# One f32 attention-and-experts kernel: new orders for slot loads, first-stage products and the last head

### What is the reference?

```python
# B, S, D, H = 2, 2048, 512, 16; HD = 32; E = 8 experts, top 2; F_E = 256
xn = layernorm(x)                                   # per token
q, k, v = heads(xn @ Wq + bq), heads(xn @ Wk + bk), heads(xn @ Wv + bv)
scores = q @ k.T / sqrt(HD) + alibi_bias            # causal
ctx = softmax(where(causal, scores, -max)) @ v      # 32 (batch, head) pairs
attn = ctx @ Wo + bo
logits = (norm_w * xn * rsqrt(mean(xn * xn) + eps)) @ router_w.T
share = top-2 of softmax(logits), summing to 1
y = sum over the two experts of share * (silu(xn @ gate_w[e]) * (xn @ up_w[e])) @ down_w[e] * 4
out = x + attn + y
```

### Which lines change?

- The slot loads of head n+2 are issued behind the third O of head n (its second sums) and not at its start; gate and up weights come as a 32nd part with each head and not as an eighth every third head. Wo, the spread matrix and the first half of the weight sums are loaded one half head sooner.
- The first stage and attention share one block. TensorE waits for the first stage's buffers by name; the exponential's table is asked for at the end of the first stage.
- The router's product is turned round: its matrix, padded with zeros to 128 columns, is the stationary operand and 512 tokens are the moving one (8 products a chunk in place of 32), and four transposes bring the rows back. They stand ahead of the v tiles.
- The first x chunk comes in four loads, its four transposes have banks of their own, and the split of Wv on GpSimd waits until the second chunk is normalised.
- The first head's maxima begin four tiles sooner (one beside each k tile of chunk 6), are folded beside the second v tile of the last chunk, and are placed ahead of the last v tiles' stores. The first head's slot is loaded a chunk sooner, between tile stores.
- The last head has an order of its own, 15 whole units (before 5), no D units, the tokens' placing at one or two steps a score unit, and Wo split on ScalarE (high) and GpSimd (low).

```diff
@@ -150,14 +152,56 @@
 
 ATTEND = attend_order()
 
-FREE_TURNS = [i for i, (kind, u, back) in enumerate(ATTEND) if kind == "M" and "O" in [a[0] for a in ATTEND[:i]]]
...
+
...
+
+    waiting = {k: [(k, u, 1) for u in range(n)] for k, n in (("V", 0), ("L", 0), ("O", 0))}
+    for kind, u, back in ATTEND:
+        if back:
+            waiting[kind].append((kind, u, 1))
+    waiting["V"] += [("V", u, 0) for u in range(NS)]
+    waiting["L"] += [("L", u, 0) for u in range(NS) if LAST_KIND[u] == "P"]
+    waiting["O"] += [("O", u, 0) for u in range(S // CH)]
+    due = [2] + [u + LAST_LAG + 3 for u in LAST_UNIT]
+    order, late = [], BACK["V"]
+    for u in range(NS + LAST_LAG + 4):
+        if u < NS:
+            order.append(("S", u, 0))
+        while waiting["L"] and (waiting["L"][0][2] or waiting["L"][0][1] < u):
+            order.append(waiting["L"].pop(0))
+        if u >= NS:
+            order += waiting["L"]
+            waiting["L"] = []
+
+        for _ in range(2):
+            if waiting["V"] and (waiting["V"][0][2] or waiting["V"][0][1] <= u - LAST_LAG):
+                order.append(waiting["V"].pop(0))
+        if waiting["O"] and due[0] <= u:
+            order.append(waiting["O"].pop(0))
+            due.pop(0)
+    assert not any(waiting.values())
+    return order
+
+
+LAST_ATTEND = last_order()
 LOOPS = (NH - 2) // HEADS_RING
 assert LOOPS * HEADS_RING == NH - 2
 
 
+def is_last(n):
+    return isinstance(n, int) and n == NH - 1
+
+
+def kinds(n):
+    return LAST_KIND if is_last(n) else KIND
+
...
-    return KIND.count(KIND[u]) * h + KIND[:u + 1].count(KIND[u])
+    return KIND.count(kinds(h)[u]) * h + kinds(h)[:u + 1].count(kinds(h)[u])
 
 
 def bank_before(u):
@@ -194,6 +238,11 @@
             ((k_st, 0, k_hi), (q_st, 0, q_hi), (k_st, HD, k_hi), (q_st, HD, q_lo), (k_st, 2 * HD, k_lo), (q_st, 2 * HD, q_hi))]
     return rows + [(k_st[ROW_BIAS:ROW_BIAS + 2, :].bitcast(F32),
                     t["bias_d"][:, bass.ds(n % H, 1), :].rearrange("r a n -> (r a) n"))]
+
+
+def values_load(t, n, r):
...
                 m_rows_ready, m_placed = sem(early, "m_rows_ready"), sem(early, "m_placed")
                 qk_stored = [sem(early, f"qk_stored{p}") for p in range(QK_RING)]
                 v_stored = [sem(early, f"v_stored{p}") for p in range(2)]
-                project(nc, sb, ps, sem, locals())
+
+                block = early.enter_context(nc.Block())
+                used = project(nc, sb, ps, sem, locals())
                 attend(nc, sb, ps, sem, locals())
             lists = sb(held, "lists", [P, NMT, 2], I32)
             w_hi = sb(held, "gu_hi", [P, E, KD, 2 * F], F32R)
@@ -329,7 +380,8 @@
...
 
-    beside = ((0,) * 2 * G + (3, 3, 3, 2), (0, 3, 3, 3, 2) + (3,) * 6 + (0,))
+    beside = ((0,) * G + (1,) * G + (3,) * TPC, (1, 3, 3, 3, 2, 3, 3, 3, 3, 0, 0, 0))
+    FIRST_ALONE = sum(beside[0][:2 * G])
     assert sum(map(sum, beside)) == NM
     ends = list(itertools.accumulate(itertools.chain(*beside)))
     units = [range(end - n, end) for end, n in zip(ends, itertools.chain(*beside))]
...
+        logit_rows = at("logit_rows", t["v_at"], [P, CH], F32)
         al = at("al", t["v_at"] + 4 * CH, [H * S // CH, 2, CH], F32R)
         w_lo = sb(ctx, "w_lo", [P, 3, KD, D], F32R)
         rw_raw = sb(ctx, "rw_raw", [P, KD, E], F32)
         nw_col = sb(ctx, "nw_col", [P, KD], F32)
-        rw = sb(ctx, "rw", [P, KD, 2 * E], F32R)
+        rw = sb(ctx, "rw", [P, KD, P], F32R)
         b_col = sb(ctx, "b_col", [P, 2, G], F32)
         v_raw = sb(ctx, "v_raw", [P, TPC, D], F32)
         stats = sb(ctx, "stats", [P, TPC, 6], F32)
...
-            return (mp, xt[:, 0], xt[:, 1])[m % FIRST_BANKS]
+            assert FIRST_ALONE == 4
+            return mp if m < FIRST_ALONE else (xt[:, 0], xt[:, 1], mp)[(m - FIRST_ALONE) % FIRST_BANKS]
 
 
         small_loaded = sem(ctx, "small_loaded")
@@ -391,6 +445,7 @@
         w_hi_done = sem(ctx, "w_hi_done")
         w_split = sem(ctx, "w_split")
         rw_ready = sem(ctx, "rw_ready")
+        x_first = [sem(ctx, f"x_first{j}") for j in range(TPC)]
         x_loaded = [sem(ctx, f"x_loaded{p}") for p in range(2)]
         ve_ready = sem(ctx, "ve_ready")
         sd_ready = sem(ctx, "sd_ready")
...
+        block = t["block"]
+
+        def turned_x(k, first=False):
+
+            return (xt[:, 0], xt[:, 1], mp[:, :], pr[:, :])[k] if first else xt[:, k % 2]
 
         def x_rows(c):
             return x[bass.ds(c * CH, CH), :].rearrange("(j p) d -> p j d", p=P)
@@ -428,7 +489,8 @@
                 sp.dma_start(w_from[w][:, :, :], t[("Wq", "Wk", "Wv")[w]].rearrange("(k p) n -> p k n", p=P)
                              ).then_inc(w_raw_loaded[w], 16)
 
-            sp.dma_start(xs[0][:, :, :], x_rows(0)).then_inc(x_loaded[0], 16)
+            for j in range(TPC):
+                sp.dma_start(xs[0][:, j], x[j * P:(j + 1) * P, :]).then_inc(x_first[j], 16)
             sp.dma_start(consts[:, :, :], t["cst"].rearrange("p (a n) -> p a n", a=5)).then_inc(consts_loaded, 16)
             load_weight(0)
             for dst, src in ((b_col[:, 0], t["bq"]),
@@ -459,14 +521,13 @@
 
...
                     sp.wait_ge(qk_stored[p], 32 + 32 * 2 * G // QK_RING * (NCH // B))
-                *rows, bias = slot_loads(t, n, r)
...
                 sp.wait_ge(k_ones, r + 1)
-                sp.dma_start(*bias).then_inc(st_loaded[r], 16)
-
-            def chunk(c, par, load, last=False):
+                for dst, src in slot_loads(t, n, r):
+                    sp.dma_start(dst, src).then_inc(st_loaded[r], 16)
+                    yield
+
+            def chunk(c, par, load, last=False, slot=()):
 
                 sp.wait_ge(xn_ready, TPC * (c + 1))
                 sp.dma_start(t["xn_d"][bass.ds(c * CH, CH), :].rearrange("(j p) d -> p j d", p=P),
@@ -486,29 +547,27 @@
                         sp.wait_ge(xn_stored[par], 16 * (c // 2 + 1))
                         sp.dma_start(xs[par][:, :, :], x_rows(c + 2)).then_inc(x_loaded[par], 16)
 
-                    if last and g == 0:
-
-                        load_slot(1, 1)
-
+
+                    if slot and g:
+                        next(slot, None)
+
+                if last:
+
+                    for p in range(2):
+                        sp.wait_ge(v_stored[p], 16 + 16 * NCH // B // 2)
+                    sp.dma_start(*values_load(t, 0, 0)).then_inc(t["v_loaded"][0], 16)
+                    sp.wait_ge(q_ones, 1)
+                    sp.wait_ge(m_rows_ready, 1)
+                    for dst, src in maxima_places(t, 0):
+                        sp.dma_start(dst, src).then_inc(m_placed, 16)
                 step = TPC // 2 if last else TPC
                 for j in range(0, TPC, step):
                     sp.wait_ge(v_low_ready, TPC + TPC * c + j + step)
                     store_values(c, par, j, step)
 
-            with nc.sync.Fori(0, NCH // 2 - 1) as i:
-                chunk(2 * i, 0, True)
-                chunk(2 * i + 1, 1, True)
-            sp.wait_ge(al_ready, 1)
-            for part in range(2):
-                sp.dma_start(t["bias_d"][part].rearrange("h (a n) -> (h a) n", n=CH), al[:, part].bitcast(F32)).then_inc(al_stored, 16)
-            load_slot(0, 0)
-            chunk(NCH - 2, 0, False)
-            chunk(NCH - 1, 1, False, last=True)
-            sp.wait_ge(q_ones, 1)
-            sp.wait_ge(m_rows_ready, 1)
-            for dst, src in maxima_places(t, 0):
-                sp.dma_start(dst, src).then_inc(m_placed, 16)
-
+            for c in range(NCH):
+                slot = load_slot(0, 0) if c == NCH - 3 else load_slot(1, 1) if c == NCH - 1 else ()
+                chunk(c, c % 2, c < NCH - 2, last=c == NCH - 1, slot=slot)
 
             sp.wait_ge(small_loaded, 16 * N_SMALL)
             for p in range(2):
@@ -522,12 +581,19 @@
                                         ALU.subtract).then_inc(w_split, 1)
 
             pool.wait_ge(xn_ready, TPC)
-            for w in range(3):
-                w_low(w)
+            w_low(0)
+            w_low(1)
+
+            pool.wait_ge(xn_ready, 2 * TPC)
+            w_low(2)
             pool.wait_ge(al_loaded, 16)
             nc.gpsimd.tensor_copy(al[:, 0], al_raw[:, :]).then_inc(al_hi_ready, 1)
             pool.wait_ge(al_hi_ready, 1)
             nc.gpsimd.tensor_tensor(al[:, 1], al_raw[:, :], al[:, 0].bitcast(F32), ALU.subtract).then_inc(al_ready, 1)
+            pool.wait_ge(al_ready, 1)
+            for part in range(2):
+                nc.gpsimd.dma_start(t["bias_d"][part].rearrange("h (a n) -> (h a) n", n=CH), al[:, part].bitcast(F32)
+                                    ).then_inc(al_stored, 16)
...
                 nc.scalar.activation(rsd[:, :], ms[:, :], ACT.Sqrt).then_inc(rsd_ready, 1)
 
-            def x_high(c, par, k):
+            def x_high(c, par, k, first=False):
                 act.wait_ge(xt_ready, KD * c + k + 1)
-                nc.scalar.activation(x_hi[par][:, k], xt[:, k % 2], ACT.Copy).then_inc(xh_ready, 1)
```

(228 more changed lines are left out.)

48 lines of the change are left out of this document (34 added, 14 removed).

### Where does the old version spend its time?

One profiled execution on the slowest core, in us unless ns is written; L12 is line 12 of the kernel. 1 busy time (PEld: TensorE's weight loads), 2 busy tenths in 40 slices (PEclk: granted clock), 3 DMA queues, 4 the chain that ended last, 5 costly groups with the idle time before them and its releaser, 6 DMA issues. The chain is left out here.

```text
span 2050.0 us, 39396 instructions
## 1 busy us (share of the span) xinstructions
PE 1928.7 (94%) x8812; PEld 1447.4 (71%) x8813; DVE 1528.5 (75%) x3463; ACT 1402.3 (68%) x2746; POOL 1376.0 (67%) x1199
## 2 busy tenths in 40 slices
PE   5999999899999999999999999999978989999996
PEld 4888878666676766667666676766745767788874
DVE  6445445788898888888888888888986866666663
ACT  3323321689899898999989999898964325555553
POOL 4121112688888888888888888888967725666664
PEclk9999998899999999999999999999988999999998
DMA  6657766533242422423324242332214775666654
GB/s 220 217 194 267 258 218 195 143 94 86 71 104 54 103 73 75 101 74 89 86 64 113 54 121 54 75 81 54 56 42 150 222 257 89 108 111 106 109 103 71
DMA packets 118489, 243.96 MB, mean 119 GB/s; under 512 B 15920, under 2 KB 52656, under 8 KB 112144
## 3 DMA queue, kind: packets, MB, share of 16 engines
q1 hardware_dynamic: 100464, 206.09, 34.6%
q0 software_dynamic: 17984, 37.38, 10.5%
HBM read 139.28 MB, written 104.21 MB: 119 GB/s over the span
## 5 line engine op out<-in xcount | busy, mean ns | idle before, releaser
L1061 POOL TENSOR_TENSOR probs_lo<-probs,probs_hi 128x512 fp32r<-128x512 f32 x800 | 1010.6, 1292 | 172.2 <-ACT probs L1092 171.8
L1091 ACT ACTIVATE probs_hi<-s_ps 128x512 fp32r<-128x512 f32 x928 | 597.8, 644 | 94.6 <-DVE s_ps L1155 89.0
L1092 ACT ACTIVATE probs<-s_ps 128x512 f32<-128x512 f32 x960 | 595.6, 651 | 0.2 <-DVE s_ps L1155 0.2
L1134 DVE TENSOR_REDUCE m_part<-m_ps 128x1 f32<-128x512 f32 x744 | 490.8, 684 | 11.1 <-PE m_ps L1369 5.6
L1385 PE MATMUL s_ps<-q_st,k_st 100*128 100x512 f32 (+3 forms) x880 | 324.8, 410 | 30.5 <-ACT probs L1092 16.6
L1369 PE MATMUL m_ps<-k_st,q_st 98*128 98x512 f32 (+2 forms) x840 | 281.9, 377 | 0.0
L1403 PE MATMUL o_ps<-probs_hi,v_split 128*96 128x512 f32 (+3 forms) x748 | 280.0, 384 | 1.0 <-POOL probs_lo L1061 0.5
L1404 PE MATMUL o_ps<-probs_lo,v_split 128*96 128x512 f32 (+3 forms) x748 | 270.8, 365 | 0.0
L1131 DVE CUSTOM_DVE_ANT_0 m_ps<-m_ps,mask_row 128x128 f32<-128x128 f32 x496 | 241.7, 497 | 19.2 <-PE m_ps L1369 12.8
L1385 PEld LDWEIGHTS s_ps<-q_st,k_st 100*128 100x128 f32 x880 | 159.8, 191 | 123.9 <-ACT probs L1092 54.4
L545 POOL TENSOR_TENSOR v_rows<-v_raw,v_rows 128x512 fp32r<-128x512 f32 x32 | 41.1, 1285 | 268.4 <-ACT v_rows L601 268.4
(11 more groups left out here) (211 smaller groups left out, 3829.2 us busy)
## 6 DMA issues: line engine op xcount, KB each, us to landing
v_d<-v_rows SPq DMA_DIRECT2D x7, 3072.0 KB, 9.3
v_split<-v_d SPq DMA_DIRECT2D x22, 768.0 KB, 8.2
k_st<-k_hi_d SPq DMA_DIRECT2D x44, 256.0 KB
q_st<-q_hi_d SPq DMA_DIRECT2D x44, 256.0 KB
xs<-in_x SPq DMA_DIRECT2D x8, 1024.0 KB, 6.8
xn_d<-xs SPq DMA_DIRECT2D x8, 1024.0 KB, 11.4
q_hi_d<-qk_hi SPq DMA_DIRECT2D x32, 256.0 KB, 7.3
q_lo_d<-qk_lo SPq DMA_DIRECT2D x32, 256.0 KB, 7.6
```

The lines of the kernel that those rows point to most:

```text
L1061: nc.gpsimd.tensor_tensor(*low_operands(u), ALU.subtract).then_inc(lo_ready_pool, 1)
L1091: nc.scalar.activation(probs_hi[:, P_SLOT[u]], scores, ACT.Exp, scale=SCALE)
L1092: nc.scalar.activation(scores if KIND[u] == "Q" else probs[:, P_SLOT[u]], scores, ACT.Exp, scale=SCALE).then_inc(p_ready, 1)
L1134: V.tensor_reduce(top, scores, AX.X, ALU.max).then_inc(m_taken, 1)
```

### What were the times without the change?

| what | us |
|---|---|
| median of 3 runs (2048.54 to 2052.06) | 2050.75 |
| the profiled execution's own time / its span | 2051.87 / 2050.0 |
| PE, DVE, ACT, POOL busy over the span | 1928.7, 1528.5, 1402.3, 1376.0 |
| 0 to 345 us, mean granted PE clock by the hundred: 0 to 100, 100 to 200, 200 to 300, then 300 to 345 | 0.91, 0.98, 0.97, 0.85 |
| 800 to 1400 us (heads in the loop): PE busy / ACT busy / granted clock | 585.0 of 600 / 545.1 / 1.00 |
| two placements of maxima in the loop, one head apart, start on the DMA queue at | 917.6 and 953.4 |
| in that head, the eight slot loads are issued from / to; third store of sums | 928.4 to 932.1; 941.4 |
| third store of sums to the next placement | 12.0 |
| share of the 16 DMA engines busy from 930 to 939, in threes of us | 1.07, 1.01, 0.94 |
| last head: placement of its maxima / last store of its sums | 1496.6 / 1556.0 |
| last head, POOL low part of one unit / split of a 128x2048 weight on POOL (first stage) | 1.29 / 4.6 |
| last head, PE: a pair of 512-column products (high, low) / one whole unit | 0.47 / about 0.86 |
| last head, DVE: placing's scans, 1518.2 to 1523.8 / conversions of Wo and its spread matrix, 1524.4 to 1529.2 | 5.6 / 4.8 |

### What was predicted before the run?

TensorE was taken as the bound nearly everywhere, busy 585 of 600 us in the loop of heads. Gains of 10 + 9 + 8 + 8 + 16 = 51 us gave 2000 us, with a range of 1982 to 2020.

### Did it help?

Change in run time: -2.7%.

The changed kernel takes 1995.38 us (median of 4 runs, 1990.77 to 2000.28), against 2051.22 for the kernel before (4 runs). The ratio is 0.973, 95% interval 0.9705 to 0.9755: 55.8 us less. The profiled execution spans 1993.3 us, against 2050.0.

A forecast was written before the change was run, and what follows sets the result against it.

The forecast's parts named there:

- The router's narrow products, 10 us from their length: First stage, router: a block of 32 narrow products falls from 3.5 to 2.2 us; eight chunks give 10 us.
- The clock behind them, 9 us: First stage: wide products keep the clock at 2.4 GHz, regaining 9 of roughly 20 us lost in mean clocks.
- The start, 8 us: Second chunk: TensorE's 9.8 us wait shrinks with GpSimd's Wv split and fills moved and an earlier start; 8 us.
- The handover, 8 us: First stage to attention: the 8.0 us wait for first maxima, low clock around it, shrinks by folding two tiles sooner.
- The loop, 0 us: Loop of heads: later slot loads just fit before the next placement; earlier store helps ScalarE a little; 0 us.
- the other danger: Loop, strongest opposite case: loads and gate weights delay each placement; 30 heads wait 2.5 us each, 75 us back, 2075 us.
- The last head, 16 us: Last head, 59.4 us from placement to last store: all four engines should need about 35 to 38; 16 us taken.
- The fifteen whole units: Last head: whole units add ten times 0.4 us on TensorE but take six low parts off GpSimd.

### Why was the prediction right in the sum and wrong in two of its terms?

The forecast was 2000 us, 51 below the kernel before; 1995.4 was measured, 56 below. The main cause of the outcome is in the first stage and at the handover to attention, which end 42 us sooner: about 24 us of that come from turning the router's product round, which shortens its blocks (10) and keeps the clock up behind them (14), 12 from the start and 8 from the handover. The next is the loop of heads, 14 us shorter, which the forecast had at nothing, and the last head, for which it had 16 us, gave 3. Those two misses all but cancel, by luck, so the sum looks better than its terms.

**The router's narrow products, 10 us from their length: right.** A block of 32 products of 16 columns took 3.5 us; eight of 512 columns with four transposes take about 2.2. Eight chunks make 10.4 us.

**The clock behind them, 9 us: right in kind, too small.** Before the change the granted clock fell to the lower level in or behind five of the eight router blocks: it was 0.54 from 70 to 75 us. TensorE had been busy up to there, but in the block with products of 16 columns. These falls cost about 14 us before the change; after it, no window of 20 us from 20 to 320 us is below 1.00. With only the narrow router put back, the first maxima came 29 us later and the kernel took 26 us more; about 15 us of it are clock in or behind the blocks and 10 the blocks' own length, and the rest of the 29 stands behind waits that are not the router's. So the turned router is the largest single cause in this change. The forecast had taken less than half of the 20 us that it read from the mean clocks as lost.

**The start, 8 us: too small.** The second chunk's wait fell from 9.8 to 2.2 us, the first chunk starts its products 2.5 us sooner (16.3 for 18.9), and about 1.8 us of low clock behind the wait went away: 12 us. The reason given was right. Before, VectorE's short steps ended when GpSimd's instruction beside them ended: one of 128x4 elements took 3.26 us, up to 36.65, and GpSimd's fill ended at 36.62. VectorE's and GpSimd's timelines before the change:

```profile
33.39 3.26 DVE L648 TENSOR_SCALAR newton<-newton 128x4 f32<-128x4 f32 x1
...
36.88 4.81 DVE L666 TENSOR_SCALAR xs<-xs,mv,rstd 128x512 f32<-128x512 f32 x4
```

```profile
33.08 3.54 POOL L532 MEMSET v_rows<- 128x2048 f32 x2
36.68 1.80 POOL L536 MEMSET k_st<- 32x2048 f32 x1
38.43 2.08 POOL L537 MEMSET q_st<- 32x2048 f32 x1
```

With GpSimd's split and fills put early again, four normalising steps took 9.3 us in place of 1.9, TensorE waited 15 us, and the kernel took 15 us more. The Trainium skill (SBUF — State Buffer, section Who interferes with whom) says that the two engines share a pair of ports, taken as an exclusive lock for a whole instruction, and that VectorE's copies, casts and tensor_scalar can need it. By that rule, the traces agree: these steps were tensor_scalar, and their ends coincide.

**The handover, 8 us: right in size, its reason covers less than half.** The gap between the last product of the first stage and the first score unit went from 9.2 us to 1.3, 7.9 less. The forecast's reason was that the maxima are folded two tiles sooner: they come 3.4 us sooner relative to the stage's end. The other 4.5 us are in the placing: from the maxima in rows to the first score unit it took 7.9 us and takes 3.4. They are now sent ahead of the last value stores, and there is no end of a block between; no run tells these two apart.

These four readings, of the router, its clock, the start and the handover, make 44 us, and the landmarks show 42; the difference no run takes apart.

**The loop, 0 us: wrong, it gave 13.9.** The step that failed was "the earlier store of the last sums helps ScalarE a little: 0 us". In the kernel before, the slot loads at a head's start stood in the queue ahead of the store of the previous head's last sums (968.5 us, behind eight loads from 964.5), and ScalarE could not copy the next sums to that buffer before it had landed: 18.0 us of waits in 25 heads, 0.7 us a head. ScalarE is busy 91% of the loop (819 of 900 us), and TensorE waits for it in turn; those waits fell from 20.0 to 11.9 us in the same stretch. With the loads moved back, the waits were 18.4 us and the thirty heads took 19.3 us longer. The gain was not even over the heads: 29 of them became 18.0 us shorter together, 0.62 us each, so that most of the wait was worth its time, and the second head became 4.1 us longer. There the other danger showed, that loads reach into the placement of the next maxima. Its placement was issued at 366.7 us, behind nine slot and value loads from 355.5 to 359.9; TensorE waited 2.1 us for it and then had the lower clock (0.50 from 371 to 376 us). With the loads moved back that wait did not come. In the later heads they just fitted, as forecast: heads fell to 35.5 us.

**The last head, 16 us: wrong, it gave 3.1 (61.8 to 58.7 us).** The step that failed was the sum of busy times, "all four engines should then need about 35 to 38 us". From the maxima to the last product with v, 55.2 us, VectorE was busy 37.6 us, ScalarE 36.4 and GpSimd 34.8, but TensorE 45.3, at a mean clock of 0.91, and it stood idle for another 9.9 us. So TensorE's own time was taken too short, and the waits that the chain through VectorE makes were put at nothing. The tokens' placing, some forty short dependent steps, stands in VectorE's line ahead of the score masks; ScalarE waits for a mask, TensorE for ScalarE. With the placing behind the head, the last product came 7.5 us sooner: TensorE stood idle for 6.2 us and was busy for 41.5, at a mean clock of 0.96. Even so it was busy for longer than the forecast had for the whole head.

Some of the placing's steps also stand still for GpSimd: beside the 4.5 us split of Wo, a cast of 128x64 elements took 3.8 us, and ScalarE waited 4.2 us for the mask behind it, in its timeline after the change:

```profile
1478.49 0.60 ACT L1197 ACTIVATE probs<-s_ps 128x512 f32<-128x512 f32 x1 [4.16 <-DVE s_ps L1266]
```

With the split behind the head, the cast took 0.18 us and the head 54.9. Eight scans took 3.8 us beside GpSimd's work and 1.1 alone. The fifteen whole units did what the forecast said of them: with five, the head took 65.0 us.

**The output stage and experts** took 492.2 us before and 494.7 after, for the same code; in six more kernels that leave it alone they took 487.9 to 494.5. No cause is claimed.

### What carries over to other kernels?

Read the granted clock behind each kind of TensorE work, and not only behind waits: a block of 3.5 us of products with 16 moving columns cost up to 3.4 us more in low clock here, and the same product with the operands exchanged cost none. Look at what stands in a DMA queue ahead of a small store that frees a buffer; a wait of 0.7 us a turn on an engine that is busy nine tenths was worth 0.62 us of the turn here. When loads are moved later, look at the first turns too, where they can run into the next thing that is waited for. Where short dependent steps on VectorE share its line with masks or drains, a sum of busy times is no forecast: put GpSimd's long instructions where VectorE has none of them, follow the chain, and take TensorE's own sum at the clock that it will have.

### What did the runs show of the hardware that was not expected?

- TensorE's clock fell to the lower level with TensorE busy 5.00 of 5 us in the window and the windows around it (0.54 from 90 to 95 us with the narrow router). It can fall inside the block: in the kernel before, the products of 16 columns start 0.11 us apart up to 70.3 us and 0.21 apart from there. And it doesn't fall for every narrow block: five of eight had a fall, in the kernel before and with the narrow router put back; none of the windows from 100 to 140 us before fell, though a block ran at 109.5.
- GpSimd's fills (MEMSET, which reads nothing) hold VectorE's tensor_scalar steps too: 9.34 us for four beside them, 1.91 alone.
- VectorE's scan of two inputs in SBUF is held by GpSimd's subtractions: eight took 5.6 us before the change, 3.8 after it and 1.1 alone. The same section of the Trainium skill (SBUF — State Buffer) says that a VectorE instruction with two SBUF inputs contends with one of GpSimd that reads SBUF; by that rule, the trace agrees.
